# An 8-batch model step of two attentions and two feed-forward layers: expert splits, chunk ends and the second attention's modulation placed elsewhere

## The edit

Expert 0 is split by VectorE alone inside the last batch of the first attention; expert 1's high part is made by ScalarE at the end of that attention, and its low part after GpSimd has issued all scatters (a new semaphore, `issued`). Expert 2's split moves into the tile loop, whose splits now run two tiles ahead in place of three. The buffers of the first attention are taken from their arena in another order, so that expert 0's place is free of those still in use. The clearing of a piece of the stage buffer moves from VectorE to GpSimd. The loads, products and vector steps of the modulation move from the start of the second attention to the stretch in front of the first routed tile; its results `gs` and `sh` are kept in buffers of their own. In the last stage the first product of the next chunk, `base(0, n + 1)`, is made in front of the wait for the split of Z.

```diff
+WAT = (0, GU0, 2 * GU0, 2 * GU0 + DN0)
...
-        closing = c.plan(18, {0: ("route",), 5: ("recip",), 8: ("rank",), 9: ("spread",), 11: ("rows",), 13: ("out",),
-                              16: ("logit",), 17: ("place",)}, ())
+        closing = c.plan(18, {0: ("route",), 5: ("recip",), 6: ("rank",), 9: ("spread",), 11: ("rows",),
+                              13: ("out",), 16: ("logit",), 17: ("place",), 19: ("expert0",)}, ())
...
+                sp.wait_ge(g.w_lo, 3)
+                load_expert(sp, g, experts, 3)
...
+                def expert1(n):
+                    act.wait_ge(a.pv_done, c.slots * NB + 4)
+                    act.wait_ge(g.w_lo, 3)
+                    act.wait_ge(g.st_in[SETS[1]], 64)
+                    act.wait_ge(g.st_clear, 2)
+                    high_part(nc.scalar, g, 1)
...
+                def expert0(n):
+                    dve.wait_ge(g.st_in[SETS[0]], 64)
+                    dve.wait_ge(g.st_clear, 2)
+                    dve.wait_ge(a.a_in, 16 * a.AB_DMAS * NB)
+                    dve.wait_ge(a.b_in, 16 * a.AB_DMAS * NB)
+                    dve.wait_ge(rows_done, 32 * NB)
+                    for i in range(3):
+                        at = slice(WAT[i], WAT[i + 1])
+                        nc.vector.tensor_scalar(g.W[:, 0, at], g.stage[SETS[0]][:, at], WS, None, ALU.mult).then_inc(g.w_hi, 1)
+                    low_part(nc, dve, g, 0)
...
+def high_part(scalar, g, e):
+
+
+    for i in range(3):
+        at = slice(WAT[i], WAT[i + 1])
+        scalar.activation(g.W[:, e, at], g.stage[SETS[e]][:, at], ACT.Copy, scale=WS).then_inc(g.w_hi, 1)
+
+
+def low_part(nc, dve, g, e):
+
+
+    for i in range(3):
+        at = slice(WAT[i], WAT[i + 1])
+        dve.wait_ge(g.w_hi, 3 * e + i + 1)
+        nc.vector.scalar_tensor_tensor(out=g.W[:, e, WIDE // 2 + WAT[i]:WIDE // 2 + WAT[i + 1]], in0=g.stage[SETS[e]][:, at],
+                                       scalar=WS, in1=g.W[:, e, at], op0=ALU.mult, op1=ALU.subtract).then_inc(g.w_lo, 1)
...
+                sp.dma_start(cn, cond).then_inc(p_in, 16)
+                sp.dma_start(vrow[0:2 * KF, :], b_emb.rearrange("(k p) -> k p", p=P)).then_inc(p_in, 16)
+                sp.dma_start(vrow[2 * KF:3 * KF, :], g_norm.rearrange("(k p) -> k p", p=P)).then_inc(p_in, 16)
+                for i in range(2):
+                    sp.dma_start(emb[i], w_emb[:, i * T0:(i + 1) * T0].rearrange("(k p) f -> p k f", p=P)).then_inc(e_in[i], 16)
                 load_expert(sp, g, experts, 2)
-                for e in (3, 4):
-                    sp.wait_ge(w_lo, 3 * (e - 2))
-                    load_expert(sp, g, experts, e)
                 sp.wait_ge(tabled, 1)
                 sp.wait_ge(g.scattered, 16 * 2 * NT)
                 sp.wait_ge(g.dummy_in, 32)
@@ -1044,8 +1095,8 @@
                     sp.dma_start(XT[i % RING][:, :, :], g.slots[bass.ds(row, P), HEAD:ROW].bitcast(F16),
                                  transpose=True).then_inc(x_in[i % RING], 16)
                     sp.dma_start(XS[i % HEADS][:, :], g.slots[bass.ds(row, P), 0:HEAD]).then_inc(h_in[i % HEADS], 16)
-                    if i in (1, 3, 4):
-                        e, taken = {1: (5, 2), 3: (7, 3), 4: (6, 4)}[i]
+                    if i in (1, 2, 3, 4):
+                        e, taken = {1: (4, 1), 2: (5, 2), 3: (7, 3), 4: (6, 4)}[i]
...
+                Q.memset(g.stage[2][F0 - 2 * P:P, 2 * GU + 2 * T0:2 * GU + 3 * T0], 0.0).then_inc(st_clear, 1)
...
+                pool.sem_inc(issued, 1)
                 pool.wait_ge(g.scattered, 16 * 2 * NT)
+                pool.wait_ge(st_clear, 1)
...
+                pe.wait_ge(p_in, 16 * 3)
+                for k in range(KF):
+                    T(MB[:, k * NB:(k + 1) * NB], cn[:, k * P:(k + 1) * P], g.ident[0:NB, 0:NB])
+                T(MB[:, KF * NB:KF * NB + 3 * KF], vrow, g.ident[0:3 * KF, 0:3 * KF]).then_inc(turned, 1)
+                pe.wait_ge(vec_set, 2)
+                for i in range(2):
+                    pe.wait_ge(e_in[i], 16)
+                    for o in range(KF):
+                        for k in range(KF):
+                            mm = MM(MB[:, P + (i * KF + o) * NB:P + (i * KF + o + 1) * NB], emb[i][:, k, o * P:(o + 1) * P],
+                                    condT[:, k, :], start=(k == 0), stop=(k == KF - 1))
+                    mm.then_inc(emb_made, 1)
...
-                act.wait_ge(g.st_clear, 2)
-                for e in range(3):
-                    if e == 2:
-                        act.wait_ge(st_clear, 1)
-                    split(e)
+                act.wait_ge(st_clear, 1)
...
-                    if 3 <= i + 3 < E:
-                        split(i + 3)
+                    if 2 <= i + 2 < E:
+                        split(i + 2)
...
-                for e in range(3):
-                    split(e)
+                    low_part(nc, dve, g, e)
+
+                dve.wait_ge(turned, 1)
+                V.tensor_copy(condT[:, :, :], MB[:, 0:KF * NB].rearrange("p (k b) -> p k b", k=KF)).then_inc(vec_set, 1)
+                V.tensor_copy(vec[:, :, :], MB[:, KF * NB:KF * NB + 3 * KF].rearrange("p (s k) -> p s k", s=3)).then_inc(vec_set, 1)
+                dve.wait_ge(vec_set, 2)
+                dve.wait_ge(emb_made, 2)
+                ss = MB[:, P:P + 2 * KF * NB].rearrange("p (s k b) -> p s k b", s=2, k=KF)
+                spread = lambda ap: ap.unsqueeze(2).to_broadcast([P, KF, NB])
+                V.tensor_tensor(g.sh[:, :, :], ss[:, 1, :, :], spread(vec[:, 1, :]), ALU.add).then_inc(mod_step, 1)
+                V.tensor_tensor(g.gs[:, :, :], ss[:, 0, :, :], spread(vec[:, 0, :]), ALU.add).then_inc(mod_step, 1)
+                dve.wait_ge(mod_step, 2)
+                V.scalar_tensor_tensor(out=g.gs[:, :, :], in0=g.gs[:, :, :], scalar=1.0, in1=spread(vec[:, 2, :]),
+                                       op0=ALU.add, op1=ALU.mult).then_inc(mod_step, 1)
+                dve.wait_ge(issued, 1)
+                split(1)
...
-                sp.dma_start(cn, cond).then_inc(p_in, 16)
-                sp.dma_start(vrow[0:2 * KF, :], b_emb.rearrange("(k p) -> k p", p=P)).then_inc(p_in, 16)
-                sp.dma_start(vrow[2 * KF:3 * KF, :], g_norm.rearrange("(k p) -> k p", p=P)).then_inc(p_in, 16)
                 load_x(0)
-                for i in range(2):
-                    load_w(4 + i, emb[i], w_emb[:, i * T0:(i + 1) * T0])
...
-                pe.wait_ge(p_in, 16 * 3)
-                for k in range(KF):
-                    mm = nc.tensor.transpose(a.bt[0][:, k * NB:(k + 1) * NB], cn[:, k * P:(k + 1) * P], g.ident[0:NB, 0:NB])
-                mm = nc.tensor.transpose(a.bt[0][:, KF * NB:KF * NB + 3 * KF], vrow, g.ident[0:3 * KF, 0:3 * KF])
-                mm.then_inc(turned, 1)
-                pe.wait_ge(vec_set, 2)
-                emb_products(0)
...
                 def modulation():
-                    dve.wait_ge(emb_made, 2)
-                    ss = a.bt[1][:, 0:2 * KF * NB].rearrange("p (s k b) -> p s k b", s=2, k=KF)
-                    over = lambda ap: ap.unsqueeze(2).to_broadcast([P, KF, NB])
-                    V.tensor_tensor(sh[:, :, :], ss[:, 1, :, :], over(vec[:, 1, :]), ALU.add).then_inc(mod_step, 1)
-                    V.tensor_tensor(gs[:, :, :], ss[:, 0, :, :], over(vec[:, 0, :]), ALU.add).then_inc(mod_step, 1)
-                    dve.wait_ge(mod_step, 2)
-                    V.scalar_tensor_tensor(out=gs[:, :, :], in0=gs[:, :, :], scalar=1.0, in1=over(vec[:, 2, :]),
-                                           op0=ALU.add, op1=ALU.mult).then_inc(mod_step, 1)
                     dve.wait_ge(g_in, 16 * 9)
                     V.tensor_scalar(gcol[:, 0:1], gcol[:, 0:1], float(D ** -0.5), None, ALU.mult).then_inc(mod_step, 1)
-                    dve.wait_ge(mod_step, 4)
-
-                dve.wait_ge(turned, 1)
-                V.tensor_copy(condT[:, :, :], a.bt[0][:, 0:KF * NB].rearrange("p (k b) -> p k b", k=KF)).then_inc(vec_set, 1)
-                V.tensor_copy(vec[:, :, :], a.bt[0][:, KF * NB:KF * NB + 3 * KF].rearrange("p (s k) -> p s k", s=3)).then_inc(vec_set, 1)
-                dve.wait_ge(vec_set, 2)
+                    dve.wait_ge(mod_step, 1)
...
+                    begun = 0 if first else 1
+
+                    def base(f, n=n):
+
+                        toks = bass.ds(n * CH, CH)
...
-                        if i < FT:
+                        if begun <= i < FT:
                             base(i)
...
                     if not last:
                         masks(n + 1)
+                        base(0, n + 1)
                     pe.wait_ge(z_split, n + 2)
```

(86 more changed lines are left out.)

## What the kernel has to compute

```python
x = x + L0_ffn(L0_cond(x, cond, Wq, Wo), w_router, w_gate, w_up, w_down)
x = x + L1_ffn(L1_cond(x, cond, W_emb, b_emb, g_norm, W_qkv, g_q, g_k, W_out), Wg, Wu, ...)

# L0_ffn: top 2 of 8 experts, H = 512, F = 352
for ex in range(e):
    hid = jax.nn.silu(x @ w_gate[ex]) * (x @ w_up[ex])
    out = out + coef[:, ex:ex + 1] * (hid @ w_down[ex])

# L1_cond: the modulation comes first
scale_shift = emb @ W_emb + b_emb
scale, shift = jnp.split(scale_shift, 2, axis=-1)
xn = _rms_norm(x, g_norm) * (1.0 + scale) + shift
qkv = xn @ W_qkv

# L1_ffn: DFF = 1408, rank-16 additions of the top 2 experts
h = jax.nn.silu(gate_base + g_lora) * (up_base + u_lora)
d_delta = h @ Ad_e.T @ Bd_e.T * SCALING
acc = acc + d_delta * we[:, None]
```

## Baseline

| | |
|---|---|
| median of 3 runs | 1980.76 us (1978.42 to 1987.78) |
| profiled execution, its own time | 1986.03 us |
| span of its trace | 1984.3 us |
| TensorE busy | 1651.1 us (83%) |
| VectorE busy | 1090.7 us (55%) |
| ScalarE busy | 567.1 us (29%) |
| GpSimd busy | 274.2 us (14%) |
| mean granted TensorE clock | 0.912 |

### Profiler output for the unedited kernel

How to read it: one execution, slowest core, us unless ns; L and a number is a source line. 1 busy time by engine, 2 the same in 40 slices (tenths; PEclk the granted TensorE clock), 3 DMA queues, 4 the chain that set the end, 5 groups by cost and what they waited for, 6 DMA issues and landing times. The chain is left out here.

```text
span 1984.3 us, 31511 instructions
## 1 busy us (share of the span) xinstructions
PE 1651.1 (83%) x10250; PEld 962.0 (48%) x10250; DVE 1090.7 (55%) x2036; ACT 567.1 (29%) x1064; POOL 274.2 (14%) x343
## 2 busy tenths in 40 slices
PE   5788888888249899845788888887899999999998
PEld 1132333232125555532344444444677777777776
DVE  4455556553546445325455566564565666665665
ACT  0333433444323223123333333332111212121121
POOL 4211111011532222221111001110000000000000
PEclk7899999999569999956788899988899999999999
DMA  4422211111588999561111011211850000000000
GB/s 161 147 60 60 59 45 42 31 43 53 183 271 144 207 192 239 100 221 32 33 44 44 16 38 32 44 43 23 143 106 1 11 11 0 11 11 0 11 11 11
DMA packets 195488, 145.42 MB, mean 73 GB/s; under 512 B 126493, under 2 KB 163121, under 8 KB 195337
## 3 DMA queue, kind: packets, MB, share of 16 engines
q1 hardware_dynamic: 179000, 109.84, 22.0%
q0 software_dynamic: 15632, 34.30, 8.1%
q10 hardware_dynamic: 768, 0.13, 0.0%
HBM read 50.95 MB, written 41.56 MB: 47 GB/s over the span
## 5 line engine op out<-in xcount | busy, mean ns | idle before, releaser
L1865 PE MATMUL d_bank<-XTh,d_wgu 128*128 (+1 forms) x1408 | 244.4, 273 | 0.0
L329 DVE TENSOR_REDUCE W<-a_bn 128x1 f32<-128x512 f32 x256 | 163.6, 686 | 85.6 <-PE a_bn L243 82.4
L1952 ACT ACTIVATE d_SG<-d_bank 128x256 f32<-128x256 f32 x264 | 101.1, 383 | 381.7 <-PE d_bank L1865 301.8
L2014 DVE SCALAR_TENSOR_TENSOR d_HF<-d_bank,d_SG 128x256 f32<-128x256 f32 x264 | 112.2, 425 | 170.6 <-ACT d_SG L1952 152.2
L1865 PE MATMUL d_bank<-XTl,d_wgu 128*128 (+1 forms) x704 | 192.3, 273 | 0.0
L311 ACT ACTIVATE W<-a_bt 128x512 f32<-128x512 f32 x256 | 144.1, 597 | 151.3 <-PE a_bt L262 150.2
L1865 PEld LDWEIGHTS d_bank<-XTh,d_wgu 128*128 128x128 f16 x1408 | 138.1, 98 | 17.8
L280 PE MATMUL a_bc<-W 128*64 128x512 f32 x512 | 142.8, 637 | 0.0
L243 PE MATMUL a_bn<-W 97*128 97x512 f16 x256 | 99.7, 422 | 48.2 <-DVE W L329 28.5
L1113 PE MATMUL b_G<-W,R 128*128 x468 | 84.8, 336 | 54.5 <-issue 54.5
L2021 DVE TENSOR_TENSOR d_H_l<-d_HF,d_H_h 128x256 f16<-128x256 f32 x264 | 112.4, 426 | 9.0
(11 more groups left out here) (286 smaller groups left out, 3067.9 us busy)
## 6 DMA issues: line engine op xcount, KB each, us to landing
W<-W SPq DMA_DIRECT2D x96, 64.0 KB, 2.9
W<-W POOLq DMA_DIRECT2D x96, 64.0 KB, 2.6
W<-in_x SPq DMA_DIRECT2D x8, 512.0 KB, 3.8
W<-W SPq DMA_DIRECT2D x32, 128.0 KB
x<-x_rows SPq DMA_DIRECT2D x8, 512.0 KB, 11.6
c_a_A<-c_H SPq DMA_DIRECT2D x64, 64.0 KB, 3.1
c_a_B<-c_H POOLq DMA_DIRECT2D x64, 64.0 KB, 2.8
c_a_CT<-c_a_CS SPq DMA_DIRECT2D x32, 128.0 KB
```

The lines of the kernel that those rows point to most:

```text
L329: self.nc.vector.tensor_reduce(self.NM[:, s * cols:(s + 1) * cols], self.bn[s % 2][:, :].rearrange("p (k n) -> p k n", k=cols), AX, ALU.ma ...
L1865: mm = MM(b[:, w * CH:(w + 1) * CH], wgu[:, f, w, KF * s + k, :], X[m][:, k, toks], start=(w == 0 and k == 0 and i == 0), stop=(k == KF - ...
L1952: nc.scalar.activation(SG[k % 3][:, :], GU[(f + 3) % 4][:, 0:CH], ACT.Silu, scale=1.0 / WS).then_inc(silu, 1)
L2014: V.scalar_tensor_tensor(out=HF[:, :], in0=b[:, CH:2 * CH], scalar=1.0 / WS, in1=SG[k % 3][:, :], op0=ALU.mult, op1=ALU.mult).then_inc(mul ...
```

## A guess before measuring

The kernel was taken as bound by TensorE in its long stretches, with the change acting at three seams where TensorE stands still: 1980.8 - 12 - 12 - 5 = 1951.8 us, predicted as 1952 us, range 1938 to 1966.

## Measured

Change in run time: -1.5%.

The changed kernel takes 1950.8 us (median of 4 runs, 1948.7 to 1956.18) against 1979.8 us in the runs beside it (median of 4, 1978.42 to 1987.78): ratio 0.9854, 95% interval 0.9832 to 0.9877, 29 us less. The two profiled executions differ by more, 36.5 us of span, since the one of before was 6 us over its median.

A forecast was written before the change was run, and what follows sets the result against it.

The forecast's parts named there:

- in front of the first routed tile and in the tile loop: Stretch before the first routed tile, and the tile loop: 14.0 us won, 2 to 3 us lost, net 12.
- start of the second attention: Without 2 MB of loads and 32 products there, weights' low parts and normalised rows ready 10 to 14 us earlier: 12.
- seven chunk ends: At each of seven chunk ends only the late table load's cost is won, 0.7 us each, 5 in all.
- The first tile: Before the first routed tile, moving the splits of experts 0 and 1 away from GpSimd's scatters takes away 14.0 us.
- The guard of expert 1's low part: Before the first routed tile, expert 1's split waits until GpSimd has issued everything; part of the 14.0 us.
- The price in the tile loop: Expert 2's split inside the tile loop adds 4.8 us on VectorE, of which 2 to 3 us show.
- The danger named in the prediction: Modulation's loads and products hold the first routed tile as long as the scatters did, tile loop loses 6 us: 1984 us.

## Looking back

### Why the prediction was right

The forecast was 1952 us, from 12 + 12 + 5; measured were 1950.8. The main cause of the gain is the modulation: with it alone put back, the kernel took 1967.55 us, 16.8 more, and the stretch from the second attention's first load to its first projection went from 19.9 to 32.9 us. The three terms, each as the traces of the kernel before and the changed one show it:

| | forecast | measured |
|---|---|---|
| in front of the first routed tile and in the tile loop | 12 | 14.2 (edge to first matmul, 42.9 to 28.7 us), less about 4 given back at the edge: 10 |
| start of the second attention | 12 | 13.0 (32.9 to 19.9 us) |
| seven chunk ends | 5 | 6.4 (last stage, 576.1 to 569.7 us) |

These add up to 29 to 30 us, the measured 29. By undoing one part at a time only the modulation is parted from noise; for the other two the stretches of the traces speak.

- **The second attention: right, mechanism and size.** The forecast was that without 2 MB of loads ahead of the weights and without the products, low parts and normalised rows would be ready 12 us earlier. VectorE, which makes both, had stood idle 13.76 us for the second 32 products; that wait is 1.57 us on a small load now. No run parts the share of the loads in the 13.0 us from that of the products. Moved into the hole in front of the routed tiles they cost little: with them there, the first routed matmul came at 557.2 us, without them at 558.4, where three scatters were stretched by 1.9 us in all. The products left TensorE busier before the first tile, as forecast, but the clock shows nothing of it: with them and without them the granted clock was 0.50 (1.2 GHz) at 558 to 560 us and 1.00 (2.4 GHz) from 562 us.
- **The chunk ends: right, mechanism and size.** TensorE waited 1.97 us at each for the split of Z, but the forecast was that only the cost of the late table load would be won, 0.7 us each, since the first slot needs VectorE's first hidden tile and VectorE is busy with its preparation. That is what came: VectorE's 0.75 us of waiting behind the table load went, TensorE's wait moved from 15.1 us on the split of Z to 6.0 us on the hidden tile, and 0.83 us of a chunk's 71.66 were won. With the chunk ends alone put back the last stage took 578.6 us, against 569.6 to 570.8 in the seven kernels with the new ones. The Trainium skill gives about 1283 ns for a table load (ScalarE: Activation LUTs, What ACT_TABLE_LOAD costs); the traces agree, with 1.28 us.
- **The first tile: the size right, the reason only in part.** The forecast took the scatter of 14.93 us for the whole cause and its 14.0 us for the gain. Counted from the edge between the stages, GpSimd was in fact done 14.5 us earlier (after 26.5 us instead of 41.0), and the first matmul came 14.2 us earlier. But taking the hold away is not enough for that. In the kernel before with the new chunk ends, five useless VectorE steps in front of the low parts made the hold vanish; GpSimd was done 10.3 us earlier, and the first matmul came only 3.2 us earlier behind the edge. With only the old splits put back the hold was absent as well, and it still took 40.6 us from the edge to the first matmul. In both, the loads of experts 3 and 4 had just been issued ahead of the first tile's rows, and the issue of their transpose took 5.48 and 4.93 us instead of 1.4. In the kernel before the hold hid these loads (the transpose took 1.40 us to issue there); with the hold gone they are the next limit, as those two kernels show, and the forecast did not name them. The change moved them as well, expert 3 into the attention and expert 4 behind the first rows, and so the full 14.2 us came. That the size was met is in part luck. No run moved the loads alone with the hold gone by other means, so their share is read from the traces only.
- **The guard of expert 1's low part: wrong.** It was to wait until GpSimd had issued everything. With the modulation alone put back it began at 539.8 us, 17 us before the last pad was out, and stretched three scatters. In the changed kernel it stays behind only since VectorE waits for the modulation's products first; that, too, is luck.
- **The price in the tile loop: not shown.** 2 to 3 us were charged for expert 2's split inside the loop. From the first routed matmul to the next stage's first load the four traces with old splits took 278 to 287 us (mean 283.8), the five with new ones 281 to 288 (mean 284.9); if there is a price, it can't be told from scatter.
- **A price that the forecast lacked: the edge.** VectorE's split of expert 0 was put where VectorE idles, but GpSimd was issuing 24 scatters then, and the stage ends when GpSimd has drained. With the new splits the edge came at 527.0 to 530.1 us, with the old ones at 522.8 to 526.7, 4 us earlier in the mean. With four scatters moved behind it the edge came 5.0 us earlier, though the kernel gained nothing (1953.0 us).
- **The splits by themselves** seem to be worth less than their term: undone alone they cost 4.3 us (1955.07 us), less than the intervals can part from nothing. The full hold does not come back with the modulation in front. The singly undone parts add up to 16.8 + 6.4 + 4.3 = 27.5 us.

The danger named in the prediction, that the modulation's products would hold the first tile back, did not come true: they ended at 554.6 us, about when the pads were out (555.0).

### What to carry to other kernels

A held engine in front of a stage is rarely the only thing that holds it: before a wait's length is booked as the gain, look for what would end last once it is gone, here the weight loads queued ahead of the first rows. Work that depends on nothing but inputs, as this modulation does, belongs in a hole where another engine issues or loads; check the hole's far end for room, as 13.8 us of products fitted into 28.7. When work is put into one engine's idle time, ask which other engine it slows, and whether that engine closes the stage.

### What the hardware showed that was not expected

- **Two kinds of hold.** A VectorE low part (two inputs and the output in SBUF, 1.6 us) beside GpSimd's scatters stretched one scatter per instruction, by 0.3 to 1.3 us, in four traces of the routed stage. In two others (the kernel before and the one with the new chunk ends alone) one scatter took 14.93 and 14.94 us, across nine such instructions back to back; in the kernel before it ended 0.85 us after the last. Where nine were stretched, the issues came one per low part, 1.6 us apart. A shift of the first low part by 1.15 us turned the second kind into the first. The held scatter began 0.19 and 0.20 us after the first low part, in the four others it was 0.23 to 0.50 us; that this offset decides is a guess. The Trainium skill has VectorE and GpSimd share a port pair under an exclusive lock, held for one instruction, at which a VectorE instruction with two SBUF inputs blocks a GpSimd one that reads SBUF (SBUF — State Buffer, SBUF: two separate sides). By that rule each low part would hold a scatter once; four traces agree, and the two with 14.9 us differ from it: there one scatter was held across nine instructions.
- **GpSimd's semaphore ran ahead of its scatters.** Raised behind the last scatter and pad in program order, it let VectorE go at 539.82 us in the kernel with the modulation alone put back, 17 us before the last pad was out (556.96). Here only the wait for something made later, the modulation's products, held VectorE back.
- **The edge came 9.1 us after GpSimd's last scatter** at the end of a stage, right behind its drain, in the kernel before (524.9 - 515.8) and after (528.5 - 519.4), with the last of the other engines done 2.4 us ahead of it in the first and 8.1 us in the second.
